# Moving evictions, a bias addition, a weight split and a tile of values at the borders of an attention and MLP kernel

### What does this kernel compute?

```python
# first stage: softmax(q k^T / 4 + mask) v, projected, + x, normalized (gamma, beta)
res = x
h = _layer_norm(x, ln1_scale, ln1_offset)
x = res + _cross_attention(h, xf_1, wq1, bq1, ..., bias_k1, bias_v1)
res = x
h = _layer_norm(x, ln2_scale, ln2_offset)
x = res + _cross_attention(h, xf_2, wq2, bq2, ..., bias_k2, bias_v2)
h = _layer_norm(x, ln_mlp_scale, ln_mlp_offset)
h = gelu(h @ w_fc1 + b_fc1) @ w_fc2 + b_fc2
return x + h
```

### What does the change do?

On ScalarE, at the border to the MLP, the evictions of Q and PT stand in front of the root and the two table loads; in the first unit of the first layer, four pairs of evictions stand in front of a copy of PT. On TensorE, between the big layers, a tile of values moves in front of the transposes of the normalized rows, and waits for banks are split by chunk. VectorE evicts a value tile before the last low half there. GpSimd splits a weight slab later, adds the second block's bias only when two pairs of hidden tiles are split (h_lo), and clears VP after some of the MLP's sums. The warming activations for gelu write another column.

```diff
--- before.py
+++ after.py
@@ -110,7 +110,7 @@
         RC = sb("RC", [P, 2, 8])
         SUM = sb("SUM", [P, BT])
         SUM0 = sb("SUM0", [P, 2, 8])
-        WARM = sb("WARM", [P, 1])
+        WARM = sb("WARM", [P, 2])
 
         ARENA = 61440
         at = (nc.sbuf_base + 127) // 128 * 128
@@ -528,23 +528,27 @@
                     weights(n, 0)
                     if ly + 1 < LAYERS:
                         sub_rows(ly + 1, 0)
-                    pool.wait_ge(q_ps, n * 2 + 2)
-                    psplit(0, lq + G1)
                     if ly + 1 < LAYERS:
+                        pool.wait_ge(q_ps, n * 2 + 2)
+                        psplit(0, lq + G1)
                         psplit(2, lv + G1)
                         weights(n, 1)
                         add_layer_bo(ly + 1, 0)
                         sub_rows(ly + 1, 1)
                     else:
                         weights(n, 1)
+                        pool.wait_ge(q_ps, n * 2 + 2)
+                        psplit(0, lq + G1)
 
                 lq, lv = nq + G0 + LAYERS * G1, nv + 1 + LAYERS * G1
                 add_layer_bo(LAYERS, 0)
                 psplit(2, lv)
                 pool.wait_ge(o_ps, half_units(hf, LAYERS) * BT)
                 psplit(3, lq)
+                pool.wait_ge(h_lo, hf * FG * TB * 2 + 4)
                 add_layer_bo(LAYERS, 1)
                 if hf + 1 < HALVES:
+                    pool.wait_ge(madd, (hf * FG * TB + 5) * BT)
                     clear()
 
 
@@ -878,19 +882,24 @@
                         values(b0 + 1, 1, lv, -5, (0,))
                         scores(b0, 0)
                         queries(b0, 0, 1, lq)
+                        norm_t(norm_index(hf, ly), 1, BANKS_WARM, range(2))
+                        pe.wait_ge(k_ev, b0 * 2 + 2)
+                        norm_t(norm_index(hf, ly), 1, BANKS_WARM, range(2, 3))
                         pe.wait_ge(q_ev, b0 * 2 + 2)
-                        pe.wait_ge(k_ev, b0 * 2 + 2)
-                        norm_t(norm_index(hf, ly), 1, BANKS_WARM)
+                        norm_t(norm_index(hf, ly), 1, BANKS_WARM, range(3, C))
                         transposes(b0, 0)
                         values(b0 + 1, 1, lv, -5, (1,))
                         pe.wait_ge(at_lo, at_now + C + 1)
                         weigh(b0, 0, 0)
                         scores(b0, 1)
+                        pe.wait_ge(at_lo, at_now + C + 2)
+                        values(b0 + 1, 1, lv, -5, (2,))
+                        pe.wait_ge(at_lo, at_now + C + 3)
+                        keys(b0 + 1, 1, 0, lk)
                         pe.wait_ge(at_lo, at_now + 2 * C)
-                        keys(b0 + 1, 1, 0, lk)
                         queries(b0 + 1, 1, 0, lq)
                         transposes(b0, 1)
-                        values(b0 + 1, 1, lv, -5, (2, 3))
+                        values(b0 + 1, 1, lv, -5, (3,))
                         weigh(b0, 0, 1)
 
                     def last_unit_to_layer():
@@ -905,10 +914,11 @@
                         keys(n + 1, 0, 0, lk + G1)
                         values(n + 1, 0, lv + G1, -5, (0, 1))
                         transposes(n, 1)
+                        values(n + 1, 0, lv + G1, -5, (2,))
                         pe.wait_ge(t_ev, n * 2 + 2)
                         norm_t(norm_index(hf, ly + 1), 0, BANKS_NEXT)
                         weigh(n, 1, 1)
-                        values(n + 1, 0, lv + G1, -5, (2, 3))
+                        values(n + 1, 0, lv + G1, -5, (3,))
                         rows(n, lq + g)
                         keys(n + 1, 0, 1, lk + G1)
 
@@ -1000,7 +1010,8 @@
             act.wait_ge(const_done, 3)
             def warm(func):
 
-                nc.scalar.activation(WARM[:], VEC[:, COL_EVEN:COL_EVEN + 1], func)
+                k = int(func == ACT.Gelu)
+                nc.scalar.activation(WARM[:, k:k + 1], VEC[:, COL_EVEN:COL_EVEN + 1], func)
 
             def whi(n, count, done, width=1024):
 
@@ -1177,9 +1188,8 @@
                         warm(ACT.Exp)
                         exps(b0, 1)
                         cx_high(b0, 0, 0)
-                        norm_high(ly, 1, BANKS_TURN, range(1))
+                        norm_high(ly, 1, BANKS_TURN)
                         turned(b0, 1)
-                        norm_high(ly, 1, BANKS_TURN, range(1, C))
                         qev(b0 + 1, 0, 0)
                         cx_high(b0, 0, 1)
 
@@ -1214,10 +1224,10 @@
                     def last_unit_to_mlp():
                         g, n = G1 - 1, b0 + (NB1 - 1)
                         exps(n, 0)
+                        qev(n, 1, g * 2 + 1)
+                        turned(n, 0)
                         root((hf * 4 + ly + 2) * 2)
                         warm(ACT.Exp)
-                        qev(n, 1, g * 2 + 1)
-                        turned(n, 0)
                         cx_high(n, g, 0)
                         exps(n, 1)
                         warm(ACT.Gelu)
@@ -1609,8 +1619,9 @@
                         vev(n + 1, 0, 0, (0,), ly + 1)
                         lows(i, 0, BANKS_NEXT, range(2))
                         cx_low(n, g, 1)
-                        lows(i, 0, BANKS_NEXT, range(2, C))
+                        lows(i, 0, BANKS_NEXT, range(2, 3))
                         vev(n + 1, 0, 0, (1,))
+                        lows(i, 0, BANKS_NEXT, range(3, C))
 
                     def last_unit_to_mlp():
                         g, n, i = G1 - 1, b0 + (NB1 - 1), norm_index(hf, LAYERS)
```

### What did one profiled run look like?

The page is one execution under the profiler, slowest core; times in us unless marked ns, Lnnn a source line. Parts: engine busy times, 40 slices in busy tenths (PEclk is TensorE's granted clock), DMA queues, the critical chain, the costliest instruction groups (busy, mean ns, idle before and its releaser), DMA issues.

```text
span 2482.8 us, 38737 instructions
## 1 busy us (share of the span) xinstructions
PE 2372.5 (96%) x14768; PEld 2038.6 (82%) x14768; DVE 1232.4 (50%) x2041; ACT 867.0 (35%) x2499; POOL 815.4 (33%) x598
## 2 busy tenths in 40 slices
PE   6888999999999999989989889999999999998999
PEld 5677888888888888878867778888888888887787
DVE  6985333344533334465679853333354333434654
ACT  5964222222422222232269542222233222223321
POOL 5974223233422323230049542223243222323100
PEclk8998999999999999999999999999999999999999
DMA  4102111012110101201220021111111110110110
GB/s 177 36 10 81 35 34 59 34 42 73 35 35 34 42 34 42 72 34 60 98 102 10 10 81 34 42 51 44 49 56 35 34 42 34 42 51 13 60 43 34
DMA packets 37764, 120.06 MB, mean 48 GB/s; under 512 B 3616, under 2 KB 3872, under 8 KB 37664
## 3 DMA queue, kind: packets, MB, share of 16 engines
q1 hardware_dynamic: 37664, 118.69, 13.8%
HBM read 114.48 MB, written 4.19 MB: 48 GB/s over the span
## 4 chain that ended last, share of the span: by engine, by line
PE 82%; POOL 7%; DVE 5%; ACT 3%; issue 2%; DMA 0%; SPq 0%; POOLq 0%; DVEq 0%; ACTq 0%
PE PS L563 69%; PE PS L794 4%; PE PS L810 4%; PE PS L802 2%; POOL XN L422 1%; POOL W L446 1%; POOL P0D L422 1%; POOL X L456 1%; POOL HF L422 1%; POOL XN L415 1%; ACT AT L1126 1%; POOL W L385 1%; ACT PS L1126 1%; PE PS L785 1%; DVE HB L1654 1%
## 5 line engine op out<-in xcount | busy, mean ns | idle before, releaser
L563 PE MATMUL PS<-AT,W 128*128 128x512 f32 x2496 | 611.9, 396 | 11.2 <-DVE AT L1421 9.5
L563 PEld LDWEIGHTS PS<-AT,W 128*128 128x128 f32 x2496 | 473.4, 191 | 117.5 <-DVE AT L1421 13.4
L485 POOL TENSOR_TENSOR PR<-PR,RC 128x512 f32<-128x512 f32 x128 | 133.3, 1042 | 977.8 <-DVE RC L1506 977.8
L1300 DVE TENSOR_TENSOR X<-PS,X 128x512 f32<-128x512 f32 x416 | 286.2, 690 | 298.0 <-PE PS L563 290.6
L563 PE MATMUL PS<-CT,W 128*128 128x512 f32 x1632 | 410.6, 401 | 14.9 <-DVE CT L1295 10.5
L563 PE MATMUL PS<-W,CX 128*128 128x512 f32 x1632 | 398.1, 397 | 7.9 <-DVE Q L1325 4.2
L563 PE MATMUL PS<-W,CT 128*128 128x256 f32 x3072 | 384.9, 284 | 0.0
L563 PEld LDWEIGHTS PS<-W,CT 128*128 128x128 f32 x3072 | 372.6, 191 | 1.3 <-issue 0.8
L563 PEld LDWEIGHTS PS<-W,CX 128*128 128x128 f32 x1632 | 300.6, 188 | 74.9 <-issue 8.1
L563 PEld LDWEIGHTS PS<-CT,W 128*128 128x128 f32 x1632 | 300.0, 190 | 74.5 <-issue 11.1
L1153 ACT ACTIVATE CX<-PS,VEC 128x512 fp32r<-128x512 f32 x128 | 88.1, 689 | 670.1 <-PE PS L810 670.1
(11 more groups left out here) (108 smaller groups left out, 2460.6 us busy)
## 6 DMA issues: line engine op xcount, KB each, us to landing
RAW<-in_wq SPq DMA_DIRECT2D x44, 512.0 KB, 4.4
RAW<-in_wo SPq DMA_DIRECT2D x44, 512.0 KB, 3.2
RAW<-in_wk SPq DMA_DIRECT2D x40, 512.0 KB, 3.3
RAW<-in_wv SPq DMA_DIRECT2D x40, 512.0 KB, 3.5
raw_c<-in_cT SPq DMA_DIRECT2D x8, 512.0 KB, 5.8
raw_x<-in_xT SPq DMA_DIRECT2D x8, 512.0 KB, 5.8
BVR<-in_bv_rows SPq DMA_DIRECT2D x8, 512.0 KB, 3.7
X<-in_x SPq DMA_DIRECT2D x4, 1024.0 KB, 11.4
```

The costliest lines, as they stand in the source:

```text
L485: nc.gpsimd.tensor_tensor(PR[:, :, 0:P], PR[:, :, 0:P], RC[:, 0, 0:BT].unsqueeze(2).to_broadcast([P, BT, P]), ALU.mult).then_inc(norm_done, 1)
L563: ins = nc.tensor.matmul(out, lhs(c, a), rhs(c, b), start=(k == 0), stop=(k == total - 1))
L1300: V_.tensor_tensor(X[:, tile, :], PS[:, bank, :], X[:, tile, :], ALU.add).then_inc(done, 1)
```

### What were the times without the change?

| what | value |
|---|---|
| median of 3 runs | 2483.79 us (2483.16 to 2483.86) |
| the profiled execution's own time | 2484.73 us |
| its span | 2482.8 us |
| busy share TensorE, VectorE, ScalarE, GpSimd | 96%, 50%, 35%, 33% |
| chain that ended last: TensorE, GpSimd, VectorE, ScalarE | 82%, 7%, 5%, 3% |
| mean granted TensorE clock | 0.987 |
| TensorE's waits for AT (VectorE), of projections | 13.9 us in 12 waits |
| TensorE's waits for XN (VectorE), of transposes | 12.0 us in 6 waits |
| TensorE's waits for X (VectorE), of products | 7.7 us in 3 waits |
| TensorE's waits for Q (ScalarE), of scores | 7.3 us in 4 waits |

### What was predicted before the run?

The prediction took TensorE, busy 96% of the span, to bound the kernel. Its terms, 2 x (4.5 + 1.5 + 1.5) + 8 = 23 us, all on TensorE's path, gave 2461 us, range 2451 to 2471.

### Faster or slower?

The kernel now needs 1.2% less time.

The changed kernel takes 2454.97 us (median of 4 runs, 2453.85 to 2455.18), the kernel before 2483.47 us (median of 4): a ratio of 0.9883, with a 95% interval of 0.9871 to 0.9895. It is 28.5 us faster; 23 us were forecast.

The account below looks back on a forecast made before the run.

Parts of the forecast that it names:

- Border between the layers: Between the two big layers, TensorE's waits of 4.4 us are filled, shortened or split: 4.5 us taken per half.
- Bias addition of GpSimd: Before the MLP's down products, the addition started after VectorE's subtraction delays nothing: 8 us for both halves, some slack included.
- some slack: Before the down products, an allowance for the memset that also moves, inside the 8 us; no size of its own.
- Border to the first layer: ScalarE idles 1.99 us before a copy while evictions stand behind it; reordered, 1.5 us per half.
- Evictions of Q and PT in front of the root and table loads: MLP border: scores start about 2.4 us sooner, but table loads then delay the normalized rows; 1.5 us kept per half.
- Weight split of GpSimd: MLP border: it leaves the root chain's way and should be ready about a microsecond before its first use.
- the feared way to end slower: First MLP weights' split about 3.5 us late per half, filled gaps reopening at the normalized rows: near 2491 us; slower 0.03.

### Why the total was near and two terms were not

The prediction was 2461 us, 23 us faster; it became 2454.97, 28.5 us faster. The direction and the reason held: TensorE bounds the kernel, its steady units leave no idle time, so what is taken from its waits at the borders stays taken. Three causes make up nearly all of it, each shown by putting that part alone back into the changed kernel: a GpSimd bias addition that had slowed VectorE (9.7 us come back), TensorE's waits between the two big layers (9.3), and a copy that stood in front of ScalarE's evictions at the border to the first layer (7.5). Two small parts follow.

1. **Border between the layers: forecast 9 us, measured 9.6.** Waits of 1.2, 1.0, 0.9 and 2.2 us per half were filled with a tile of values, shortened by evicting one step earlier, or split so that values and keys could run on. The traces show 4.78 and 4.80 us gained; put back alone, the kernel took 2464.23 us, 9.3 us more, with the same four waits. Nothing behind the border took it back.

2. **Bias addition of GpSimd: forecast 8 us, measured 9.7.** It had started 0.2 us ahead of a VectorE subtraction with both inputs in SBUF, which then took 4.93 us instead of 0.69, and TensorE waited 4.21 us (first half) and 3.07 (second) for the sums behind it. The forecast took these waits, 7.3 us, and some slack; most of the rest is TensorE at half clock behind the longer wait, where 36 products took 10.78 us against 8.79 in the changed kernel. Started after the subtraction, it costs nothing, because VectorE then works from PSUM. Put back alone: 2464.66 us, 9.7 us more, with a subtraction of 4.94 us. The Trainium skill ("SBUF — State Buffer", "Who interferes with whom") says that a VectorE instruction with two SBUF inputs contends with a GpSimd instruction that reads SBUF, and that one with at most one SBUF input, outside the modes that use both ports, does not; this trace agrees, with 4.94 us against 0.69 for a sum from PSUM beside the same kind of addition. The memset that moved as well was thought to add slack; put back alone it changed nothing (2455.30 us), because behind the late addition it falls beside work from PSUM.

3. **Border to the first layer: forecast 3 us, measured 5.5 in the traces and 7.5 when put back alone (2462.50 us).** The step that was too small took ScalarE's idle 1.99 us before a copy as the whole price, 1.5 us per half. The copy held up the evictions behind it, so the low parts of the normalized input came late. With the copy put back TensorE waited 1.50 and 0.37 us for them, close to each other, and behind these waits its granted clock fell to 0.55: six products took 2.98 us, 0.50 us each, against about 0.24 at full clock. In the first half the waits cost 1.6 us and the clock about as much again (2.0).

4. **Evictions of Q and PT in front of the root and table loads, border to the MLP: forecast 3 us, measured 0.4 in the trace and 1.4 by the medians, neither clear of chance.** The step "the scores start 2.4 us sooner, but the loads delay the normalized rows; I keep 1.5 us" was mis-sized. The scores did start sooner (their wait fell from 2.77 to 0.43 us), but the transposes of the normalized rows, next in TensorE's order, then waited 3.31 us instead of 0.17, because the rows themselves came only 0.3 us earlier: the root ended 1.8 us later, and the weight split that left its way (next point) gave 2.1 us back. All waits from the scores to the first hidden products add to 2.77 + 0.17 + 2.31 = 5.25 us before and 0.43 + 3.31 + 0.69 + 0.81 = 5.24 us after in the first half, and to 6.48 and 5.25 us in the second. With the root first again the kernel took 2456.32 us, and its trace differed by -0.40 and +0.83 us in the halves; between runs in which nothing of this stretch differs it moved by up to 1.4 us. The earlier root bought nothing there, since VectorE stood idle 1.50 us for the late scores, of which it takes a maximum in the middle of the scaling of the rows.

5. **Weight split of GpSimd: no term of its own in the forecast; 1 us of waits over both halves, 2.2 us by the medians.** It did leave the way of the root chain: a step on four columns that took 2.21 us beside the split takes 0.16. With the evictions of Q and PT in front of the root, only 0.5 us of that holding up is left when the split is put back early (wait for the rows 3.80 us instead of 3.31; 2457.18 us in all). The forecast had it a microsecond ahead of its first use; it ended at 1049.24 and the first hidden products started at 1052.06. So the feared way to end slower, weights that come late, did not occur.

By the traces the stretches touched shrank by 26.6 us (9.58 + 9.54 + 5.52 + 1.95 for the four places, where 9 + 8 + 3 + 3 were forecast). So the total came near in part by luck: one term too large made up for some of three that were too small. Another 3.2 us of the profiled pair lie in the two first attentions, whose instructions are the same. At least part of that is chance: the first transposes of the normalized rows started at 190.23 us before, at 188.39 after, and between 187.55 and 191.94 in the runs with one part put back.

### What carries over to other kernels?

Where one engine is busy without a gap between borders, a wait taken out at a border is kept whole, so the waits before its instructions can be summed; but look what that engine waits for next before counting an earlier start, because reordering on a helper engine may only move the wait. Waits of TensorE cost more than their length where its clock falls behind them: here two of 1.5 and 0.4 us cost twice that. A long GpSimd instruction that reads SBUF belongs beside VectorE work that comes from PSUM: beside such an addition a VectorE sum from PSUM took 0.69 us, a subtraction of two SBUF inputs 4.94.

### What did the runs show of the hardware that was not expected?

- With the copy of PT put back early, TensorE's granted clock fell from full (2.4 GHz) to half (1.2 GHz) behind waits of 1.50 and 0.37 us with 0.97 us of work between them (0.55 on average over the next 2.5 us). It fell too, with the bias addition put back early, behind a wait of 3.07 us (0.59 over the next 4 us), but not in the second half of the kernel before behind another wait of 3.07 us, where 36 products took 8.61 us against 10.17. The same idle time can thus cost between nothing and 1.6 us more.
- In the changed kernel's first half the wait of 3.31 us went over, at its end, into about 6 us at half clock, from 1043 to 1049 us: six output products took 2.91 us, against 2.21 in the second half behind an equal wait.
- A VectorE instruction on only four columns is held up as long as a large one when both its inputs lie in SBUF: 2.21 us instead of 0.16 beside GpSimd's split in the kernel before, 0.65 us when a similar step met the last part of the split that was put back early. The reciprocal on four columns, which has one input, took 0.18 us beside that same split.
